# A gated recurrence with a quantized feed-forward: order of the first loads and place of the weights' preparation

### Which function is being tuned?

```python
# 16 sequences x 256 steps x 256 features; per step of the recurrence:
r = decay * r + k_t * v_t                 # k = v = ctx
inp = (q_t * r) @ Wi.T + bi               # q = layernorm(x)
gate = sigmoid(inp @ Wg.T + bg)
blended = gate * state + (1 - gate) * inp
state = tanh(blended @ A.T + inp @ Bm.T)
out_t = state @ Wo.T + bo
# then
x = x + out
y = layernorm(x)
# _bitlinear: rows of the input rounded to 8 bits by their largest value,
# weights to -1, 0, 1 by the mean of their absolute values
g, u = _bitlinear(y, w_gate), _bitlinear(y, w_up)      # 256 -> 1024
x = x + _bitlinear(silu(g) * u, w_down)                # 1024 -> 256
```

### Which lines change?

The loads of the start go out in another order: `decay` and `wi` move to ScalarE's queue, ahead of its table load, followed by `a`, `wg`, `bm`, `wo`; on SyncE's queue `bi` and `bg` stand ahead of tile 1, `w_gate` ahead of tile 2, and `bo` and the first two residual tiles between `w_up` and `w_down`. `bo` gets a semaphore of its own. The two parts of A are made sooner, and the pieces of the weights' preparation are spread over the steps of tiles 0 to 2, one of the six sums now on VectorE. At tile 0 the first new state stands ahead of `square` and `input` on ScalarE, and at step 3 `prepare` stands behind `kept_full` and `kept_low` on VectorE.

```diff
--- before.py
+++ after.py
...
 
-SUM_AT = {(-1, 4): 0, (-1, 6): 1, (0, 0): 2, (0, 2): 3, (0, 5): 4, (0, 6): 5}
-TOTAL_AT = {(0, 0): 0, (0, 3): 1, (0, 7): 2}
-CAST_AT = {(0, 4): 0, (0, 7): 1, (1, 0): 2, (1, 2): 3, (1, 4): 4, (2, 2): 5}
+SUM_AT = {(0, 0): 0, (0, 1): 2, (0, 2): 3, (0, 4): 4, (0, 6): 5}
+SUM_ON_VECTOR_AT = {(0, 0): 1}
+TOTAL_AT = {(0, 1): 0, (0, 4): 1, (0, 7): 2}
+CAST_AT = {(1, 0): 0, (1, 1): 1, (1, 2): 2, (1, 6): 3, (2, 1): 4, (2, 6): 5}
 WEIGHTS_AT = {
-    (0, 1): (("mean", 0),), (0, 2): (("inverse", 0), ("round", 0)), (0, 3): (("clamp", 0), ("round", 1)),
-    (0, 4): (("clamp", 1), ("mean", 1)), (0, 5): (("inverse", 1),), (0, 6): (("round", 2), ("clamp", 2)),
-    (0, 7): (("round", 3),), (1, 0): (("clamp", 3), ("mean", 2)), (1, 1): (("inverse", 2), ("round", 4)),
-    (1, 3): (("clamp", 4),), (1, 6): (("round", 5),), (1, 7): (("clamp", 5),),
+    (0, 2): (("mean", 0), ("inverse", 0)), (0, 3): (("round", 0),), (0, 4): (("clamp", 0),),
+    (0, 5): (("mean", 1), ("round", 1)), (0, 6): (("clamp", 1), ("inverse", 1)), (0, 7): (("round", 2),),
+    (1, 0): (("clamp", 2),), (1, 1): (("round", 3),), (1, 3): (("mean", 2),), (1, 5): (("clamp", 3), ("inverse", 2)),
+    (1, 6): (("round", 4),), (1, 7): (("clamp", 4),), (2, 0): (("round", 5),), (2, 2): (("clamp", 5),),
 }
...
         attn_w = sems("attn_w", 5)
-        decay_loaded, small_w = sem("decay_loaded"), sem("small_w")
+        decay_loaded, small_w, bo_loaded = sem("decay_loaded"), sem("small_w"), sem("bo_loaded")
         ffn_w = sems("ffn_w", 3)
...
             sem(n) for n in ("z_unit_done", "z_inverse_done", "z_limit_done", "bg_halved"))
-        w_summed, w_totalled, w_joined, w_meaned, w_scaled, w_rounded, w_clamped, w_ready = (
-            sem(n) for n in ("w_summed", "w_totalled", "w_joined", "w_meaned", "w_scaled", "w_rounded",
+        w_totalled, w_joined, w_meaned, w_scaled, w_rounded, w_clamped, w_ready = (
+            sem(n) for n in ("w_totalled", "w_joined", "w_meaned", "w_scaled", "w_rounded",
                              "w_clamped", "w_ready"))
+        w_summed = sems("w_summed", 3)
         squared, carried, scanned = sem("squared"), sem("carried"), sem("scanned")
...
             load_front(0)
-            sp.dma_start(decay_sb[:, :], decay).then_inc(decay_loaded, 16)
-            sp.dma_start(wi_sb[:, :, :].rearrange("p k n -> p (k n)"), wi).then_inc(attn_w[0], 16)
-            load_front(1)
             sp.dma_start(bi_sb[:, :], bi).then_inc(small_w, 16)
             sp.dma_start(bg_sb[:, :], bg).then_inc(small_w, 16)
-            sp.dma_start(bo_sb[:, :], bo.to_broadcast([P, DIM])).then_inc(small_w, 16)
+            load_front(1)
+            sp.dma_start(w_f32[0][:, :], w_gate).then_inc(ffn_w[0], 16)
             load_front(2)
-            for m, src in enumerate((w_gate, w_up, w_down)):
-                sp.dma_start(w_f32[m][:, :], src).then_inc(ffn_w[m], 16)
+            sp.dma_start(w_f32[1][:, :], w_up).then_inc(ffn_w[1], 16)
+            sp.dma_start(bo_sb[:, :], bo.to_broadcast([P, DIM])).then_inc(bo_loaded, 16)
             load_residual(0)
             load_residual(1)
+            sp.dma_start(w_f32[2][:, :], w_down).then_inc(ffn_w[2], 16)
             for p in range(-8, TILES + 1):
...
                 if tile == 0:
-                    pool.wait_ge(small_w, 48)
+                    pool.wait_ge(bo_loaded, 16)
                 r = x_res[tile % RING]
...
                 if tile == 0:
-                    act.wait_ge(small_w, 48)
+                    act.wait_ge(small_w, 32)
                     nc.scalar.activation(bg_half[:, :], bg_sb[:, :], ACT.Copy, scale=0.5).then_inc(bg_halved, 1)
...
             def sum_weights(piece):
...
                 act.wait_ge(ffn_w[m], 16)
-                if piece:
-                    act.wait_ge(w_summed, piece)
+                if m and not half:
+                    act.wait_ge(w_summed[m - 1], 2)
+                if half:
+                    act.wait_ge(w_summed[m], 1)
                 nc.scalar.activation(abs_junk[:, :], w_half(w_f32, m, half), ACT.Abs,
-                                     accum_out=w_abs_sum[:, piece:piece + 1]).then_inc(w_summed, 1)
+                                     accum_out=w_abs_sum[:, piece:piece + 1]).then_inc(w_summed[m], 1)
 
...
             def prepare(tile, s):
-                if (tile, s) == (-1, 5):
+                if (tile, s) == (-1, 3):
                     act.wait_ge(a_unit_done, 1)
...
 
+            def load_square(n, dst, src):
+                act.dma_start(dst[:, :, :].rearrange("p k n -> p (k n)"), src).then_inc(attn_w[n], 16)
+
+            act.dma_start(decay_sb[:, :], decay).then_inc(decay_loaded, 16)
+            load_square(0, wi_sb, wi)
             act.wait_ge(pool_const, 1)
             nc.scalar.activation(abs_junk[:, 0:1], ones[:, 0:1], ACT.Silu)
-            for n, (dst, src) in enumerate(((wg_sb, wg), (bm_sb, bm), (a_sb, a), (wo_sb, wo)), start=1):
-                act.dma_start(dst[:, :, :].rearrange("p k n -> p (k n)"), src).then_inc(attn_w[n], 16)
+            load_square(2, a_sb, a)
+            load_square(1, wg_sb, wg)
+            load_square(3, bm_sb, bm)
+            load_square(4, wo_sb, wo)
             for p in range(FIRST_PHASE, END_PHASE):
...
                 seed(p)
+                if p == 0:
+                    new_state(p, 0)
                 square(p + 2)
                 input(p + 1)
-                new_state(p, 0)
+                if p != 0:
+                    new_state(p, 0)
                 prepare(p, 0)
...
             def find_units():
 
-                dve.wait_ge(attn_w[3], 16)
+                dve.wait_ge(attn_w[2], 16)
                 nc.vector.tensor_reduce(a_max[:, :], a_sb[:, :, :].rearrange("p k n -> p (k n)"), AX.X, ALU.max,
...
 
+            def sum_on_vector(piece):
+                m, half = piece // 2, piece % 2
+                dve.wait_ge(ffn_w[m], 16)
+                nc.vector.tensor_reduce(w_abs_sum[:, piece:piece + 1], w_half(w_f32, m, half), AX.X, ALU.add,
+                                        apply_absolute_value=True).then_inc(w_summed[m], 1)
+
             def prepare_weights(what, n):
...
                     make_units()
-                if (tile, s) == (0, 0):
+                if (tile, s) == (-1, 5):
                     split_a()
+                if (tile, s) in SUM_ON_VECTOR_AT:
+                    sum_on_vector(SUM_ON_VECTOR_AT[tile, s])
                 for what, n in WEIGHTS_AT.get((tile, s), ()):
...
                 kept_high(p, 3)
-                prepare(p, 3)
                 kept_full(dve, nc.vector, p, 3)
                 kept_low(dve, nc.vector, p, 3)
+                prepare(p, 3)
                 up_quarter(p - 2, 0)
...
                     if tile == 0:
-                        pe.wait_ge(attn_w[2], 16)
+                        pe.wait_ge(attn_w[3], 16)
                     after(pe, inp_done, tile)
...
                     if tile == 0:
-                        pe.wait_ge(attn_w[3], 16)
+                        pe.wait_ge(attn_w[2], 16)
                     after(pe, cand_done, tile)
...
                     m = TOTAL_AT[tile, s]
-                    pe.wait_ge(w_summed, 2 * m + 2)
+                    pe.wait_ge(w_summed[m], 2)
                     if m:
```

### What does the profiler show before the change?

How to read it: one execution, slowest core, us unless ns; L and a number is a source line. 1 busy time by engine, 2 the same in 40 slices (tenths; PEclk the granted TensorE clock), 3 DMA queues, 4 the chain that set the end, 5 groups by cost and what they waited for, 6 DMA issues and landing times.

```text
span 408.0 us, 16498 instructions
## 1 busy us (share of the span) xinstructions
PE 367.5 (90%) x5790; PEld 331.4 (81%) x5880; DVE 342.9 (84%) x1316; ACT 260.5 (64%) x694; POOL 208.6 (51%) x681
## 2 busy tenths in 40 slices
PE   1488999999999999999999999999999999998833
PEld 1477888889899999999898999999999998986412
DVE  4256779899999999999999999999999999988681
ACT  2436557676666776677767766667666776665532
POOL 2135566555555655555565655556555555644200
PEclk9957699999999999999999999999999999999695
DMA  8900112224242334343323232234333422103222
GB/s 261 369 27 2 40 42 63 59 64 74 52 74 72 81 80 80 81 80 79 81 58 82 57 86 59 67 75 81 80 80 81 80 55 50 39 26 37 54 52 64
DMA packets 54035, 30.83 MB, mean 76 GB/s; under 512 B 36417, under 2 KB 52929, under 8 KB 53569
## 3 DMA queue, kind: packets, MB, share of 16 engines
q1 hardware_dynamic: 53376, 28.72, 29.6%
q10 hardware_dynamic: 576, 1.05, 0.8%
HBM read 17.17 MB, written 4.19 MB: 52 GB/s over the span
## 4 chain that ended last, share of the span: by engine, by line
PE 78%; issue 7%; DVE 5%; ACT 3%; POOL 3%; DMA 2%; SPq 1%; another core or an unknown queue 0%; POOLq 0%; DVEq 0%; ACTq 0%
PE z_bank L869 26%; PE z_bank L919 15%; PE front L899 7%; PE down_bank L1003 7%; PE front L912 6%; PE z_bank L953 6%; PE u_bank L989 5%; PE g_bank L989 3%; PE front L964 2%; DMA bo_sb<-bo 1%; POOL kept_lo L232 1%; ACT state L377 1%; PE g_bank L974 1%; ACT silu L452 1%; DMA hq_t<-hq 1%
## 5 line engine op out<-in xcount | busy, mean ns | idle before, releaser
L224 POOL TENSOR_TENSOR kept<-state,scaled_gate 128x32 f32<-128x32 f32 x223 | 58.2, 261 | 124.0 <-ACT state L377 122.9
L377 ACT ACTIVATE state<-z_bank 128x32 f32<-128x32 f32 x256 | 50.6, 198 | 99.1 <-PE z_bank L869 94.8
L869 PEld LDWEIGHTS z_bank<-kept_hi,a_part 128*128 128x128 f16 x2040 | 84.3, 97 | 23.7 <-DVE kept_hi L620 8.8
L869 PE MATMUL z_bank<-kept_hi,a_part 128*128 128x16 f16 x2040 | 89.8, 170 | 5.3 <-DVE kept_hi L620 2.9
L869 PE MATMUL z_bank<-kept_lo,a_part 128*128 128x16 f16 x2040 | 90.8, 171 | 2.6 <-DVE kept_lo L232 1.0
L869 PEld LDWEIGHTS z_bank<-kept_lo,a_part 128*128 128x128 f16 x2040 | 69.0, 96 | 9.2 <-POOL kept_lo L232 1.9
L232 POOL TENSOR_TENSOR kept_lo<-kept,kept_hi 128x32 f16<-128x32 f32 x223 | 57.8, 259 | 26.9 <-DVE kept_hi L620 13.5
L620 DVE TENSOR_TENSOR kept_hi<-state,scaled_gate 128x32 f16<-128x32 f32 x255 | 49.2, 193 | 21.4 <-ACT state L377 18.3
L1003 PE MATMUL down_bank<-w_q,hq_t 128*128 128x256 bf16 x256 | 58.4, 282 | 8.4 <-DVE x_out L810 5.4
L452 ACT ACTIVATE silu<-g_bank,gu_step 128x512 f32<-128x512 f32 x64 | 44.0, 688 | 16.7 <-remote 12.8
L753 DVE TENSOR_TENSOR h<-silu,u_bank 128x256 f32<-128x256 f32 x128 | 53.0, 416 | 0.8 <-ACT h_round L460 0.6
(11 more groups left out here) (90 smaller groups left out, 693.1 us busy)
## 6 DMA issues: line engine op xcount, KB each, us to landing
x_in<-x SPq DMA_DIRECT2D x32, 128.0 KB, 2.3
ctx_in<-ctx_t SPq DMA_DIRECT2D x32, 128.0 KB, 2.5
x_res<-x SPq DMA_DIRECT2D x32, 128.0 KB, 2.3
out<-x_out SPq DMA_DIRECT2D x32, 128.0 KB, 1.7
w_f<-w_gate SPq DMA_DIRECT2D x1, 1024.0 KB, 7.0
w_f<-w_up SPq DMA_DIRECT2D x1, 1024.0 KB, 9.0
w_f<-w_down SPq DMA_DIRECT2D x1, 1024.0 KB, 11.1
hq_t<-hq SPq DMA_TRANSPOSE x32, 3.3
```

The costliest lines, as they stand in the source:

```text
L224: ops.tensor_tensor(kept[:, :, :], state_before(eng, tile, s), scaled_gate[tile % 2][:, :, s, :], ALU.mult).then_inc(kept_done[s], 1)
L377: nc.scalar.activation(state[tile % 2][:, :, s, :], z[tile % 2][:, :, s, :], ACT.Tanh, scale=z_scale).then_inc(state_done[s], 1)
L869: last = nc.tensor.matmul(z[tile % 2][:, n, s, :], a_part[part][:, k, n * P:(n + 1) * P], kept_part[:, k, :], start=False, stop=True, skip ...
```

### How fast was the old version?

| | |
|---|---|
| time, median of 3 runs (lowest to highest) | 410.33 us (409.65 to 411.07) |
| profiled execution: time, span | 409.97 us, 408.0 us |
| busy share of the span | TensorE 90%, weight loads 81%, VectorE 84%, ScalarE 64%, GpSimd 51% |
| chain of work that ended last | TensorE 78%, issue 7%, VectorE 5%, ScalarE 3%, GpSimd 3%, DMA 2% |
| HBM read, written | 17.17 MB, 4.19 MB |

### Did it help?

New time over old: 0.9929, so faster.

The changed kernel takes 407.0 us (median of 6 runs, 406.33 to 408.0), the kernel before 410.12 us (median of 6, 409.11 to 411.07) on the same occasion: ratio 0.9929, 95% interval 0.9907 to 0.995, so 2 to 4 us faster. It was forecast faster, at 406.4 us within 403.6 to 408.9. The profiled execution took 406.35 us with a span of 404.2 us.

The account below looks back on a forecast made before the run. The prediction held the first 65 us to be all the change touches, with GpSimd waiting 13.1 us for the residual tile. It summed 2.8 + 2.0 - 0.9 = 3.9 us, 410.3 to 406.4 us, range 403.6 to 408.9.

Parts of the forecast that it names:

- A matrix costs some 2.6 us of transfer; GpSimd resumes 2.6 to 2.9 us sooner.: At the start, the residual tile loaded ahead of w_down ends GpSimd's 13.1 us wait 2.6 to 2.9 us sooner.
- The other loads: At the start, waits for decay, x_in of tile 1 and wi move forward too and should not take over.
- The first state no longer stands behind square and input, and a sum and the scan give most of that back.: Tile 0, up to step 1: 1.1 us after the seed avoided, mostly given back by VectorE's 1.1 us sum and scan.
- Both terms together: Residual tile ahead of w_down plus the earlier first state of tile 0: together 2.8 us gained.
- Tile 0 takes 2.0 us less, tile 1 stays, tile 2 takes 0.9 more.: Work between steps: tile 0 2.0 us less, tile 1 near 13.2 us, tile 2 0.9 us more.
- the steady part takes 10.6 us a tile: After the first 65 us, one tile takes about 10.6 us and the change leaves this alone.
- The strongest way to the other side: Reordered loads give no head start, late casts stall TensorE, tile 2 pays over 2 us: 412 us; slower 0.04.

Follow-up runs that it names:

- the old tables: Changed kernel with the four tables of before (sums, totals, VectorE's pieces, casts), no sum on VectorE: 404.88 us, ratio 0.9872; again 405.71 us, 0.9885.
- the tables alone: Kernel before with only the new tables placing sums, totals, casts and weight pieces, one sum on VectorE: 410.35 us, ratio 1.001.

### Why was the prediction right?

The main cause of the measured 3.1 us (410.12 to 407.0, ratio 0.9929, interval 0.9907 to 0.995) is the new order of the first loads, in which the residual tile stands ahead of the third 1 MB matrix instead of behind it: alone it made the kernel 2.6 us shorter (1.8 to 4.6). The second cause is one line, VectorE's preparation of weights moved behind the two small operations on which TensorE waits in step 3: alone 1.8 us (1.5 to 3.0). Spreading the preparation over three tiles, the larger part of the diff, gained nothing that can be measured and may cost up to a microsecond. The earlier place of tile 0's first state and of A's two parts was not run by itself.

- **"A matrix costs some 2.6 us of transfer; GpSimd resumes 2.6 to 2.9 us sooner."** Right mechanism, but the matrix is not all of it. GpSimd's wait for the residual tile ended at 16.41 us instead of 18.43, and at 15.79 in a second profile: 2.0 and 2.6 us. (Three other profiles with the old order of the loads have 18.9, so the gain may be up to 3.1 us.) About 0.6 of the 2.0 us came with `w_up`, the second 1 MB matrix, which itself landed at about 14.8 us instead of 15.4; the place ahead of the third one gave about 1.4, and up to 2.2 in the other profiles, where 2.6 was forecast. No run moved the residual tile alone. With nothing changed but the loads, the wait ended at 16.10, the first state moved by the same 2.3 us, the tiles kept their lengths and the kernel took 407.28 us against 409.86. With the loads as before and GpSimd's addition to the residual tile moved behind the next tile's normed input (the layernorm's result, for which TensorE waits), the first state came 5.9 us sooner though the residual landed no sooner, so it was that wait alone which held the start beyond 20.03 us. The other loads had no say in it, as was forecast: wi, decay and A land sooner, but the gate's activation moved only from 14.29 to 13.86 us. By the Trainium skill (DMA: Bandwidth & Descriptors, Queues, rings and completion order) the descriptors of one ring are taken in order; the trace agrees, with the residual tile landing 1.6 us behind `w_up` once it stands ahead of `w_down`, and 3.0 us behind it before.
- **"The first state no longer stands behind square and input, and a sum and the scan give most of that back."** At tile 0 the first state went ahead of two other operations on ScalarE, the square for a later tile's scan and the input of tile 1; a sum of weights went onto VectorE. Right in size, incomplete on what gives it back. From GpSimd's resumption to the first state it takes 6.35 us instead of 7.48, 1.1 less, and step 0 to 1 takes 2.22 instead of 1.34, 0.9 more. Not the sum alone makes it longer: with the old tables, without that sum, the step takes 2.22 us as well. There VectorE's scan waits for ScalarE's square, which the first state has overtaken, and `kept_hi`, the small VectorE product on which TensorE's next step waits, stands behind the scan. In the changed kernel the sum and the square end together (23.34 and 23.27 us), so each alone would suffice; with the tables alone, where the square is not late, the sum alone made the step 2.12 us long. Both terms together were put at 2.8 us and measured 2.0 + 1.1 - 0.9 = 2.3 us.
- **"Tile 0 takes 2.0 us less, tile 1 stays, tile 2 takes 0.9 more."** Measured: step 0 to 1 set aside (it belongs to the term above), tile 0 takes 2.3 us less, tile 1 0.35 less, tile 2 0.67 more. In a second profile tile 0 takes 1.7 us less, at a granted clock of 0.60 instead of 0.73. The sizes held. The prediction named the fewer large operations on VectorE and, beside them, the line at step 3, and both are there: set against the kernel before, and again without step 0 to 1, the line alone took 1.0 us out of tile 0, the tables alone 1.3. But the line also took 0.36 out of tile 1 and gave nothing back, and that kernel took 408.06 us against 409.86 (ratio 0.9945, interval 0.9927 to 0.9963). The tables gave all of theirs back and more: 0.8 in step 0 to 1 of tile 0, 0.5 in tile 1, 0.66 in tile 2; that kernel took 410.35 us against 410.2. That the steady part takes 10.6 us a tile is a misreading: tile 2 takes that, the later ones 10.95; no term of the sum rests on it. The changed kernel with the old tables took 405.71 us, beside 406.44 with the new ones, with overlapping ranges.
- **The sum.** Forecast 3.9 us, 406.4 us, as 2.8 up to step 1 and 1.1 in the tiles. The first profile has 2.3 and 2.0, the second 2.7 and 1.2. That the first part came so near is in part luck: the 0.6 us that came with `w_up` stood in no term. The lead was 4.26 us at tile 3 in the trace, 3.8 at the end of the span, and 3.1 in the medians (3.8 in a later set of runs, 406.44 against 410.2 us). Part of the loss on the way has a place: in tile 9 step 0 to 1 takes 1.85 us instead of 1.51, told below. The rest is no larger than what the last 25 us of a run vary by, over 1 us between profiles. The loads alone and the line alone add up to 4.4 us by the medians; the changed kernel with the old tables, which has both, came out 4.5 under the kernel before (405.71 against 410.2).
- **The strongest way to the other side**, that the reordered loads give no head start and the late casts cost tile 2 over 2 us, did not come: tile 2 pays 0.67 us.

### What carries over to other kernels?

At the start of a kernel look for an engine that stands, in program order, before work that others need: here GpSimd waited 13.1 us for a tile needed only much later, behind 3 MB that was no more urgent. The load can be moved (2.3 us here) or the waiting operation (5.9 us here), but the second also holds in every later pass, where it cost 0.47 us a tile. Such a move confined to the start would avoid that; no run here tried it. Within a recurrence, count not how much side work a step carries, but whether it stands ahead of an operation on the chain: with the same 1.4 us of VectorE work the step was 2.50 us long when it stood ahead of `kept_lo`, the small operation that TensorE waits for, and 1.47 when it stood behind.

### What did the runs show of the hardware?

- Beside a 128x1024 rounding or clamp on VectorE, GpSimd's 128x32 subtraction takes 0.57 to 0.77 us instead of 0.25, and VectorE's 128x32 product 0.60 instead of 0.19 beside GpSimd's 128x256 addition. The Trainium skill (GPSIMD Engine Reference, Key points) says that GpSimd "shares its SBUF interfaces with VectorE", with contention against VectorE's instructions in a 2-port mode or with two SBUF inputs; the traces agree that the two slow each other; whether the rounding and the clamp run in a 2-port mode no run shows. The second direction, in which GpSimd slows VectorE, went unpriced before the addition was moved. The 0.41 us longer product is the likeliest part of the 0.47 us a tile, with 1.64 instead of 1.20 us for that step.
- VectorE stood for 0.3 us where nothing held it, ahead of the scan of tile 9, in all three profiles with the new tables (the changed kernel twice, the tables alone), and in none without them. The wait list of the changed kernel, VectorE, one line of 100 to 200 us:

```profile
DVE r_run L676 <- issue: 0.3, 1, 0.3
```

  There the step takes 1.85 us instead of 1.51. In the kernels with the old tables the gap of this stretch is 0.2 us long and falls ahead of `x_out`, and their step takes 1.50 or 1.51 us. The Trainium skill (Runtime: NRT & Kernel Launch, Instruction fetch mechanics) has each engine refill its instructions in blocks of 256, with a cost "mostly hidden". It would fit that a changed count of instructions moves the block's border onto the chain; no run here shows that it is this.
- TensorE's granted clock in the first 4 us behind the last state was 0.68 before, 0.52 in the changed kernel (0.76 in its second profile) and 1.00 in one profile with the old tables (0.50 in the second, over 378 to 382 us). Of the two levels, 1.00 is 2.4 GHz and 0.50 is 1.2 GHz; the values between are stretches that had both. From the last state to the end it took 24.8 us in the profile with 1.00 and 25.6 to 26.2 in those of the kernel before, the changed one and the single parts, for the same work. The kernel with the addition moved had 0.99 for 8 us there, 0.50 in the next 8, and took 26.6. These differences of over a microsecond follow no edit.
